# Two block hand-overs of a two-layer kernel: first channel groups loaded in the weights' block; token factors loaded in parts of four rows and their fp16 rows loaded in the statistics' block

## The edit

The loads of the first four channel groups are issued in the weights' block, behind the weights. At the end of `stats0` VectorE makes the fp16 halves of the factors ahead of the scaled weights, and SyncE issues the stores of these halves ahead of the `r_rows` loads. Each `r_rows` load, there and in the loop of `project0`, becomes four DMAs of four token rows with a semaphore each, and GpSimd waits for each part. The `rt` buffers live from the start; GpSimd sets them to one at the start of `stats0`, and their first loads are issued in `stats0`, between the two `r_rows` loads.

```diff
--- before.py
+++ after.py
@@ -96,6 +96,9 @@
                                  (p.group_mat, io["group_mean"])):
                     sp.dma_start(dst[:, :], src).then_inc(loaded, 16)
 
+                for k in range(len(p.xg)):
+                    load_group(sp, p, io, k, GROUP * k)
+
             @block.vector
             def _(dve):
                 step = chained(dve, dve_step)
@@ -151,6 +154,12 @@
 
 
 
+def load_group(engine, p, io, k, first):
+    x_by_channel = io["x"].rearrange("c (t p) k -> c p t k", p=128)
+    for c in range(GROUP):
+        engine.dma_start(p.xg[k][:, c, :, :], x_by_channel[first + c]).then_inc(p.xg_loaded[k], 16)
+
+
 def stats0(nc, p, io):
 
 
@@ -159,15 +168,11 @@
     N, KT = p.N, p.KT
     ROW = KT * N
     XR = 4
-    x_by_channel = io["x"].rearrange("c (t p) k -> c p t k", p=128)
     with ExitStack() as ctx:
         sb = lambda n, s, d: ctx.enter_context(nc.sbuf_tensor(n, s, d))
         ps = lambda n: ctx.enter_context(nc.psum_tensor(n, [128, 512], F32))
 
-        xg = [p.x_rows[k][:, :, :].rearrange("p i k -> p (i k)")[:, 0:GROUP * ROW].rearrange(
-            "p (c t k) -> p c t k", c=GROUP, t=KT) for k in range(2)]
-        xg += [p.r_rows[k][:, :, :].rearrange("p i k -> p (i k)")[:, 0:GROUP * ROW].rearrange(
-            "p (c t k) -> p c t k", c=GROUP, t=KT) for k in range(2)]
+        xg = p.xg
         sq = [sb(f"sq{k}", [128, GROUP, ROW], F32) for k in range(2)]
         csum = [sb(f"csum{k}", [128, ROW], F32) for k in range(2)]
         S1 = sb("S1", [128, ROW], F32)
@@ -198,7 +203,7 @@
         psG = ps("psG")
         psK = ps("psK")
         psH = ctx.enter_context(nc.psum_tensor("psH", [128, 128], F16))
-        xload = [p.sem(f"xg_loaded{k}") for k in range(XR)]
+        xload = p.xg_loaded
         consts = p.sem("stats_consts")
         dve_step = p.sem("stats_dve_step")
         act_sums = p.sem("sums_by_act")
@@ -224,6 +229,8 @@
         r_stored = p.sem("scaled_rstd_stored")
         kappa_ready = p.sem("kappa_ready")
         kappa_stored = p.sem("kappa_stored")
+        rows_stored = p.sem("factor_rows_stored")
+        rt_ones = p.sem("rt_ones_set")
         BODIES = NG // XR
 
         def channel(k, c):
@@ -232,17 +239,12 @@
         with nc.Block() as block:
             @block.sync
             def _(sp):
-                def load(k, first):
-                    for c in range(GROUP):
-                        sp.dma_start(xg[k][:, c, :, :], x_by_channel[first + c]).then_inc(xload[k], 16)
-                for k in range(XR):
-                    load(k, GROUP * k)
                 with sp.Fori(0, BODIES - 1) as i:
                     for k in range(XR):
 
 
                         sp.wait_ge(sq_ready, XR * i + k + 1)
-                        load(k, (XR * i + XR + k) * GROUP)
+                        load_group(sp, p, io, k, (XR * i + XR + k) * GROUP)
                 for k in range(2):
                     g = NG - XR + k
                     sp.wait_ge(sq_ready, g + 1)
@@ -258,20 +260,25 @@
                 sp.wait_ge(const_zeroed, 1)
                 for u in range(QT):
                     sp.dma_start(p.const_rows[32 * u:32 * u + 5, u, :], p.kappa_rows[:, :]).then_inc(stored, 16)
-                sp.wait_ge(r_stored, 16)
-                for k in range(2):
-                    sp.wait_ge(sq_ready, NG)
-                    sp.dma_start(p.r_rows[k][:, :, :].rearrange("p i k -> p (i k)"),
-                                 p.r_full[k * IB:(k + 1) * IB, :].rearrange("i k -> (i k)").partition_broadcast(128)
-                                 ).then_inc(p.r_loaded[k], 16)
                 sp.wait_ge(halves_ready, 1)
                 for row, half in enumerate((0, 1, 0)):
                     sp.dma_start(p.norm_rows[5 + row].rearrange("(t p) k -> p t k", p=128),
-                                 halves[:, half, :].rearrange("p (t k) -> p t k", t=KT)).then_inc(stored, 16)
-                sp.wait_ge(stored, 16 * 7)
+                                 halves[:, half, :].rearrange("p (t k) -> p t k", t=KT)).then_inc(rows_stored, 16)
+                sp.wait_ge(r_stored, 16)
+                sp.wait_ge(sq_ready, NG)
+                load_factors(sp, p, 0, 0)
+                sp.wait_ge(rows_stored, 16 * 3)
+                sp.wait_ge(rt_ones, 1)
+                for k in range(2):
+                    load_factor_rows(sp, p, k, k)
+                load_factors(sp, p, 1, 1)
+                sp.wait_ge(stored, 16 * 4)
 
             @block.gpsimd
             def _(pool):
+                for k in range(2):
+                    last = pool.memset(p.rt[k][:, :, :], 1.0)
+                last.then_inc(rt_ones, 1)
                 pool.memset(expo[:, 0:1], -0.5).then_inc(pool_step, 1)
                 pool.wait_ge(pool_step, 1)
 
@@ -490,16 +497,33 @@
                 step(dve.tensor_copy(wscale[:, 0:1], psG[:, 4:5]))
                 step(dve.tensor_scalar(rstd[:, 2, :], rstd[:, 0, :], wscale[:, 0:1], None, ALU.mult))
                 dve.sem_inc(r_ready, 1)
+                step(dve.tensor_copy(halves[:, 0, :], rstd[:, 0, :]))
+                step(dve.tensor_tensor(halves[:, 1, :], rstd[:, 0, :], halves[:, 0, :], ALU.subtract))
+                dve.sem_inc(halves_ready, 1)
                 step(dve.reciprocal(wscale[:, 1:2], wscale[:, 0:1]))
                 step(dve.tensor_tensor(wscale[:, 1:2], wscale[:, 1:2], p.st0[:, 0:1], ALU.mult))
                 step(dve.tensor_scalar(wsc[:, :], p.w64[:, :], wscale[:, 1:2], None, ALU.mult))
                 step(dve.tensor_copy(p.wh[:, :], wsc[:, :]))
                 step(dve.tensor_tensor(p.wl[:, :], wsc[:, :], p.wh[:, :], ALU.subtract))
-                step(dve.tensor_copy(halves[:, 0, :], rstd[:, 0, :]))
-                step(dve.tensor_tensor(halves[:, 1, :], rstd[:, 0, :], halves[:, 0, :], ALU.subtract))
-                dve.sem_inc(halves_ready, 1)
                 step(dve.tensor_copy(p.s_rows[:, :], psH[:, :]))
 
+
+
+def load_factors(engine, p, row, k):
+
+    for u in range(IB // QT):
+        at = slice(u * QT, (u + 1) * QT)
+        src = p.r_full[bass.ds(row * IB + u * QT, QT), :]
+        engine.dma_start(p.r_rows[k][:, at, :].rearrange("p i k -> p (i k)"),
+                         src.rearrange("i k -> (i k)").partition_broadcast(128)).then_inc(p.r_loaded[k][u], 16)
+
+
+def load_factor_rows(engine, p, row, k):
+    r1_of = p.norm_rows[5:8, :, :].rearrange("h (g m u) k -> u h g m k", m=IB // QT, u=QT)
+    for u in range(QT):
+        src = r1_of[u, :, bass.ds(row, 1), :, :]
+        engine.dma_start(p.rt[k][32 * u:32 * u + 3, :, :], src.rearrange("h g m k -> h (g m) k")
+                         ).then_inc(p.rt_loaded[k], 16)
 
 
 def project0(nc, p, io):
@@ -515,16 +539,13 @@
         SR = 3
         yh = [sb(f"yh{k}", [C, IB, 128], F16) for k in range(2)]
         yl = [sb(f"yl{k}", [C, IB, 128], F16) for k in range(2)]
-
-        rt = [sb(f"rt{k}", [128, QT, N], F16) for k in range(2)]
         sig = sb("sig", [128, 4, QT, C], F32)
         stage_a = [sb(f"stage_a{k}", [128, NCH, IB, 2, CH], F16) for k in range(SR)]
         stage_b = [sb(f"stage_b{k}", [128, NCH, 2, CH, IB], F16) for k in range(SR)]
 
         zset = [ctx.enter_context(nc.psum_tensor(f"zset{k}", [128, QT, 2 * C], F32)) for k in range(4)]
         x_loaded, r_loaded = p.x_loaded, p.r_loaded
-        rt_ones = p.sem("rt_ones_set")
-        rt_loaded = [p.sem(f"rt_loaded{k}") for k in range(2)]
+        rt, rt_loaded = p.rt, p.rt_loaded
         normed = p.sem("x_times_r")
         y_hi = p.sem("y_hi_done")
         y_lo = p.sem("y_lo_done")
@@ -540,8 +561,6 @@
         SETS = 2 * QUADS
         BODIES = NB // 2
         LO0 = 4
-        r1_of = p.norm_rows[5:8, :, :].rearrange("h (g m u) k -> u h g m k", m=QB, u=QT)
-
         def quad_of(j):
 
             blk = j // QB
@@ -571,12 +590,6 @@
         with nc.Block() as block:
             @block.sync
             def _(sp):
-                def load_rt(row, k):
-                    for u in range(QT):
-                        src = r1_of[u, :, bass.ds(row, 1), :, :]
-                        sp.dma_start(rt[k][32 * u:32 * u + 3, :, :], src.rearrange("h g m k -> h (g m) k")
-                                     ).then_inc(rt_loaded[k], 16)
-
                 def store(i, blk):
                     sp.wait_ge(lo_done, i * SETS + (2 * QB * (blk + 1) + LO0))
                     for stage, dst in ((stage_a, p.a_parts), (stage_b, p.b_parts)):
@@ -590,14 +603,9 @@
                             sp.wait_ge(y_lo, i * QUADS + (k + 1) * KT * QB)
                             row = 2 * i + 2 + k
                             sp.dma_start(x[k][:, :, :], io["x"][:, bass.ds(row * IB, IB), :]).then_inc(x_loaded[k], 16)
-                            sp.dma_start(r[k][:, :, :].rearrange("p i k -> p (i k)"),
-                                         p.r_full[bass.ds(row * IB, IB), :].rearrange("i k -> (i k)")
-                                         .partition_broadcast(128)).then_inc(r_loaded[k], 16)
```

(21 more changed lines are left out.)

## What the kernel has to compute

```python
def reference(x, ...):                       # x: (1, 384, 384, 128), float32
    x = x + _L0_conv_ref(_gn(x), ...)        # layer 0
    x = x + _L1_conv_ref(_gn(x), ...)        # layer 1
    return x

def _L0_conv_ref(x, ln1_g, ln1_b, W_proj, W_gate, ln2_g, ln2_b, W_ab):
    xn = _layernorm(x, ln1_g, ln1_b)         # over the 128 channels
    a1, a2, b1, b2 = jnp.split(xn @ W_proj, 4, axis=-1)
    g = jax.nn.sigmoid(xn @ W_gate)
    a = jax.nn.sigmoid(a1) * a2
    b = jax.nn.sigmoid(b1) * b2
    ab = jnp.einsum('bikc,bjkc->bijc', a, b)
    return g * (_layernorm(ab, ln2_g, ln2_b) @ W_ab)

def _L1_conv_ref(pair, Wa, ba, Wb, bb):
    left = jnp.einsum('bikd,ed->bike', pair, Wa) + ba
    right = jnp.einsum('bkjd,ed->bkje', pair, Wb) + bb
    return pair + jnp.einsum('bikd,bkjd->bijd', left, right)
# _gn: group norm with 32 groups of 4 channels over all tokens
```

## Where the time went without the edit

| | |
|---|---|
| time, median of 3 runs | 4302.11 us (4301.3 to 4303.75) |
| the profiled execution's own time | 4307.13 us |
| its span in the profile | 4305.4 us |
| mean granted TensorE clock | 0.952 |
| busy share: TensorE, its weight loads, VectorE, ScalarE, GpSimd | 84%, 68%, 67%, 57%, 56% |
| DMA queue of SyncE | 1366.01 MB, 89.9% of 16 engines' time |
| memory traffic | 317 GB/s over the span |

### Its profile

How to read it: one execution, slowest core, us unless ns; L and a number is a source line. 1 busy time by engine, 2 the same in 40 slices (tenths; PEclk the granted TensorE clock), 3 DMA queues, 4 the chain that set the end, 5 groups by cost and what they waited for, 6 DMA issues and landing times. The chain is left out here.

```text
span 4305.4 us, 83894 instructions
## 1 busy us (share of the span) xinstructions
PE 3601.4 (84%) x29669; PEld 2922.1 (68%) x29669; DVE 2875.2 (67%) x5124; ACT 2474.9 (57%) x3849; POOL 2395.8 (56%) x1223
## 2 busy tenths in 40 slices
PE   6995999999998799997688888767777767887887
PEld 3554888888887688886344444457777765676666
DVE  7985777777776466667788888768888862222222
ACT  5874777777776455554566666546666642222222
POOL 1114666666665455554688888799999940000000
PEclk9997999999999899998899999989999988998899
DMA  7774898989887999995888888579999989999998
GB/s 245 266 256 161 289 315 285 317 292 309 299 290 218 365 373 384 382 380 216 312 324 323 324 324 321 220 224 328 325 329 327 327 296 402 406 406 407 405 404 333
DMA packets 959421, 1367.90 MB, mean 318 GB/s; under 512 B 25082, under 2 KB 817076, under 8 KB 953140
## 3 DMA queue, kind: packets, MB, share of 16 engines
q1 hardware_dynamic: 959284, 1366.01, 89.9%
HBM read 834.48 MB, written 531.44 MB: 317 GB/s over the span
## 5 line engine op out<-in xcount | busy, mean ns | idle before, releaser
L814 PE MATMUL mix_bank<-mix_pb,mix_pa 128*128 128x384 f16 x2304 | 771.0, 335 | 236.3 <-DMA mix_pa<-a_parts 236.3
L815 PE MATMUL mix_bank<-mix_pb,mix_pa 128*128 128x384 f16 x2304 | 769.0, 334 | 0.0
L816 PE MATMUL mix_bank<-mix_pb,mix_pa 128*128 128x384 f16 x2304 | 768.7, 334 | 0.0
L643 PE MATMUL zset<-const_rows,pj_rt 128*128 128x256 f16 x2304 | 628.7, 273 | 45.1 <-DMA pj_rt<-norm_rows 45.1
L1352 PE MATMUL sqbank<-kap,half_ones 128*128 128x128 f16 x2304 | 512.7, 223 | 180.1 <-DVE sq_stage L1419 137.7
L645 PE MATMUL zset<-wh,pj_yh 128*128 128x256 f16 x2304 | 628.8, 273 | 0.0
L646 PE MATMUL zset<-wl,pj_yh 128*128 128x256 f16 x2304 | 628.7, 273 | 0.0
L647 PE MATMUL zset<-wh,pj_yl 128*128 128x256 f16 x2304 | 628.6, 273 | 0.0
L910 DVE SCALAR_TENSOR_TENSOR mix_o<-mix_bank,mix_res 128x384 f32<-128x384 f32 x384 | 206.5, 555 | 565.1 <-PE mix_bank L816 401.3
L697 DVE SCALAR_TENSOR_TENSOR zset<-zset,pj_sig 128x512 f32<-128x512 f32 x576 | 401.9, 699 | 267.6 <-ACT pj_sig L669 267.6
L814 PEld LDWEIGHTS mix_bank<-mix_pb,mix_pa 128*128 128x128 f16 x2304 | 332.5, 144 | 300.9 <-issue 241.8
(11 more groups left out here) (228 smaller groups left out, 10071.9 us busy)
## 6 DMA issues: line engine op xcount, KB each, us to landing
mix_pb<-b_parts SPq DMA_DIRECT2D x128, 1152.0 KB, 10.3
mix_pa<-a_parts SPq DMA_DIRECT2D x128, 1152.0 KB, 12.9
x_rows<-in_x SPq DMA_DIRECT2D x24, 3072.0 KB, 14.9
r_rows<-r_full SPq DMA_DIRECT2D x24, 3072.0 KB, 18.8
a_parts<-pj_stage_a SPq DMA_DIRECT2D x72, 1024.0 KB, 5.2
b_parts<-pj_stage_b SPq DMA_DIRECT2D x72, 1024.0 KB, 9.0
ab_sum<-mix_o SPq DMA_DIRECT2D x128, 576.0 KB, 7.8
join_x<-in_x SPq DMA_DIRECT2D x96, 768.0 KB
```

What stands on the lines that cost most here:

```text
L643: pe.matmul(dst, lhsT=rt[k][:, t0 // QT, kt * 128:(kt + 1) * 128], rhs=p.const_rows[:, u, w], start=True, stop=False)
L814: pe.matmul(dst, lhsT=a_hi, rhs=b_hi, start=(kt == 0), stop=False)
L815: pe.matmul(dst, lhsT=a_hi, rhs=b_lo, start=False, stop=False)
L816: last = pe.matmul(dst, lhsT=a_lo, rhs=b_hi, start=False, stop=(kt == KT - 1))
```

## A guess before measuring

It took VectorE as pace-setter of the statistics and TensorE as busy 100% of the time in the projection. Gains at two hand-overs, 5.5 + 14.6 = 20.1 us, gave 4282 us, range 4273 to 4294.

## Timing with the edit

New time over old: 0.9963, so close to no change.

The changed kernel takes 4284.03 us (median of 6 runs, 4280.71 to 4288.18) against 4301.04 us (4296.3 to 4303.75, 6 runs on the same chip). The ratio is 0.9963, 95% interval 0.9953 to 0.9972: 12 to 20 us less. The profiled execution took 4282.96 us, its span is 4281.2 us.

The account below looks back on a forecast made before the run.

Parts of the forecast that it names:

- First step: At the statistics' start: channel group 0, issued right behind the weight loads, lets VectorE start its sums earlier; gain 5.5 us.
- Second step: At the statistics' end: factor-row stores go ahead of the token factors; first projection matmul at 361.2 us, gain 14.6 us.
- Third step: In the projection: TensorE is busy 100% at full clock, so the start's shift goes through to the end.
- the way to the other side: In the loop: SyncE's longer issue of four-part factor loads holds back stage stores 2 us beyond slack, costing 44 us.

## Looking back

### Why the prediction was right, and where its terms were off

I forecast 4282 us (4273 to 4294) and a gain of 20.1 us; measured were 4284.0 us and 17.0 us, with 12 to 20 us as the interval. The direction, the mechanism and the path were right. Two terms of the sum were mis-sized in opposite directions, and one was missing: the first part gave 6.4 us instead of 5.5, the second 12.6 instead of 14.6, and 1.0 us was lost to the clock. That makes 18.0 us; that the forecast came this close is in part luck, as the first error hid some of the other two.

**Main cause.** Of the 19.0 us by which the first projection matmul came earlier, 12.6 arose between the store of the token factors (the layer norm's factor of each token) and that matmul. The kernel before issued the stores of the fp16 factor rows behind two loads of token factors of 3 MB each, on one queue, and the statistics' block could not end before these stores had landed. The change issues them ahead. With the stores and the loads of the factor rows into `rt` put back behind the factors and all else as changed, the first projection matmul moved from 356.85 to 369.70 us, and the ratio to the kernel before from 0.9963 to 0.9984, which is what the earlier group loads reach by themselves (0.9985). The stores took 14.0 to 15.2 us to land behind the factors and 2.4 to 3.5 us ahead of them. This fits the Trainium skill, "DMA: Bandwidth & Descriptors", section "Queues, rings and completion order", by which descriptors are consumed in the order of their ring and the semaphore's increment lands only after all earlier writes of the same DMA engine.

**First step, the early group loads, 5.5 us forecast: right, 0.9 us too small.** VectorE's first sum came 6.2 us earlier and the factors' store 6.4 us. With this part alone, the kernel took 4294.9 against 4301.8 us (ratio 0.9985, interval 0.9976 to 0.9995). The 0.6 us that I took off, for SyncE's issues and for GpSimd's memsets beside VectorE's, did not arise: the issues ended at 24.80 us and the statistics' block began at 25.27 us, 0.04 us later than before, and VectorE's memset beside GpSimd's two new ones took 1.02 us as without them. It was close, though: in the kernel with the early group loads alone the issues ended at 25.14 us and the block began at 25.55 us, 0.3 us later than before.

**Second step, the new order at the end of the statistics' block, 14.6 us forecast: right in its mechanism, 2 us too large.** From the store of the factors to the first projection matmul it was 30.0 us before and 17.4 us after, 12.6 us less; I had put 15.4 us. The mis-sized term is SyncE's time: from the first store of the factor rows to the last factor load I forecast 8.9 us, and it took 10.0 (341.74 to 351.78 us). In the kernel before a whole 3 MB load had been issued in 0.4 us (0.83 us for two); the quarters took 2.59 us for the first four and 2.83 us for the second four, 0.65 and 0.71 us each on average. So GpSimd started 12.9 us behind the factors' store instead of 11.7. The factor-row loads, behind 3 MB of factors, held TensorE for another 0.9 us after GpSimd's first operand was done, where I had both arrive together.

**What I treated as one gain is two that need each other.** Start from the kernel with the early group loads alone, whose first projection matmul is at 369.62 us. Order alone (the stores ahead, but `rt` set and loaded in the projection's block) brought it to 364.65 us; place alone (`rt` set and loaded in the statistics' block, but behind the factors) brought nothing, 369.70 us; both together 356.85 us. The place pays only once the rows are stored early. The small loads then also go ahead of the second 3 MB of factors; what that is worth by itself was not measured.

**Third step, the shift goes through the projection: right but for 1 us.** TensorE was busy without a gap, and the loads in four parts cost nothing that shows: with each factor load as one DMA the kernel took 4284.56 us, ratio 0.9963 (0.9949 to 0.9977) against 0.9963. So the way to the other side that I had named, stage stores held back by the 66 issues added in the loop, did not occur. The missing term is the granted clock: after each kernel's pause of 32 us or more TensorE began at 0.50, which is 1.2 GHz of 2.4. Half clock lasted about 3.8 us before and 5.75 us after, and the 19.0 us at the first matmul were 18.0 us at the last. Over the seven kernels, this stretch took about 3 to 6 us without relation to the length of the pause: 5.75 us after 32.5 us of idle time, but about 3 us after 32.4 us of it in the kernel without the early group loads. The Trainium skill, "TensorE: Matmul & The Clock Gate", section "What's actually happening", says that the number of slow matmuls at a start varies from run to run of the same kernel. No two traces here are of the same kernel, so they can't confirm it; they do show 2.8 to 5.8 us over kernels that differ only in the loads and stores around the two block boundaries. Nothing ties the lost 1 us to the change, and that it is scatter is likely but not shown.

**The end.** The spans of the two profiled executions differ by 24.2 us, 18.0 of them at the end of the projection. The stretch of the first channel-wise product alone took 598.0 us before and 592.9 us after, in the same code, and 590.9 to 595.2 us in the five other kernels. The profiled execution of the kernel before, at 4307.13 us, was a long one: its six timed executions took 4303.75 us at most. The medians' 17.0 us agree with the 18.0 us.

### What to carry to other kernels

- A small transfer on which a block's end or the next stage waits is issued ahead of large ones that have time. Here 0.9 MB of stores, and the small loads that need them, cost 12.9 us behind 6 MB. The change also computes their data 2 us sooner on VectorE; no run shows what that is worth by itself.
- Moving work out of a stage gains nothing while the same data arrive late. Ask of each part of such a change what it is worth without the others, and experiment with one left out and one alone.
- When a change is worth less than half a per cent, read it at a mark in the trace right behind the changed code. Later stages took several us more or less in the same code here (590.9 to 598.0 us in one of them).

### What was not expected of the hardware

- The issue of the same DMA took very different times. The three stores of 0.9 MB together took 1.50 us ahead of the factors and 1.55 us behind 6 MB of factors in two loads, but 7.58 us (5.1 us for the longest) behind the same 6 MB in eight loads. A 3 MB load of factors took 0.36 to 0.72 us. An issue time from one row is not a constant, and the bytes waiting ahead do not set it alone; what does, no trace here shows.
- GpSimd's two memsets of 128x1536 fp16 took 2.69 us beside VectorE's memset, which took 1.02 us with them and without them. VectorE needed 1.34 us for each of the same two in the kernel before, so GpSimd was as fast here.
